# Ring attention in half units: 512 queries at a time for maxima, transposes and exponentials

## The chip, the cores and the metric

The kernel runs on one core of one Trainium2 chip. The metric is device microseconds of one execution. Five engines work side by side, each through its own queue in order: TensorE (PE, its weight loads listed as PEld), VectorE (DVE), ScalarE (ACT), GpSimd (POOL) and SyncE (SP), which issues the DMAs here. They meet only at semaphores.

## What is computed

Four sequences of 1024 tokens, 128 wide, go through six layers with residuals: a causal attention block with experts, a state-space layer, the same block again, a spectral layer, ring attention, and the spectral layer again. The change concerns ring attention alone, here called with 4 x 1024 tokens:

```python
q = (hidden_states @ w_q).reshape(b, s, HEADS, HEAD_DIM).transpose(0, 2, 1, 3)   # HEADS 16, HEAD_DIM 8
def step(carry, kv):                      # one block of 128 keys
    num, den = carry
    k_blk, v_blk = kv
    s_blk = jnp.einsum('bhqd,bhkd->bhqk', q, k_blk) * scale
    m = jnp.max(s_blk, axis=-1, keepdims=True)
    e = jnp.exp(s_blk - m)
    num = num + jnp.einsum('bhqk,bhkd->bhqd', e, v_blk)
    den = den + jnp.sum(e, axis=-1, keepdims=True)
    return ((num, den), None)
...
return num / den                          # then out @ w_o
```

Each query has one maximum per block of 128 keys and head, eight in all, and there is no correction between blocks. So all eight maxima of a query must be known before its exponentials.

## The kernel before

The two causal attentions and ring attention share one function, `attention(tag, causal, ...)`; ring attention calls it with `causal` false. After a preparation (norm, projections, parts of q and k written to DRAM and loaded back as stacks of bfloat16 parts), the work is cut into units: `U = GROUPS * B` = 16, one per sequence b and group g of four heads, each with all 1024 queries.

A unit is worked on twice. First its **scores**, 64 pieces: one piece is a matmul of 128 queries by 512 keys into one of three PSUM banks (L530), which VectorE reduces to four row maxima (L552); that frees the bank. When all 64 are in, GpSimd negates the maxima and splits them into three bfloat16 parts in five operations (L568 to L572), TensorE transposes these in eight pieces of 128 queries (L583), ScalarE copies the result to `m_t` (L593), and SyncE stores it with four DMAs, one per head, 24 rows of 1024 columns, into the rows of `q_stack` behind the parts of q (L603). A key matmul then gets score minus maximum in one go.

Second, the **key steps**: 16 of them, for two halves h of 512 queries and eight blocks kt of 128 keys. A step is two pairs of key matmuls (`st_pe`, L633), two exponentials of 1024 columns on ScalarE (L745), and the matmul with v (`weigh`, L653), which is issued one step late. Behind the last block of each half ScalarE takes the sum out of PSUM (`take`, L734), TensorE turns it (`turn_o`, L661) and VectorE divides it (`normalise_dve`, L702, L704).

`score_plan` fixes TensorE's order. The first `NS` = 64 pieces come first, then the maxima of unit 0, then `EARLY` = 24 pieces of unit 1. Within the key steps of unit u it then spreads the next 64 pieces (from 24 pieces into unit u + 1 to 24 pieces into unit u + 2), by their costs, over three places of each step: one after each pair of key matmuls, two after `weigh`. The output of unit u's first half is turned at step `O_AT` = 10, that of the second at step `LATE_O` = 2 of unit u + 1, and the maxima of unit u + 1 are transposed at the end of step `M_AT` = 12. Scores, transposes of maxima and outputs take the three banks in turn, and the plan writes down whom each use has to wait for (`take_bank`). The first key matmul of a unit waits for its four stores (`m_in`). SyncE's loop (L774 to L779) stores the maxima of unit u + 1 and then, once unit u is done, loads the stacks of the next sequence for its group with six DMAs.

Of the kernel before, what the change touches and what calls it, by code (L numbers as in the profile page):

```python
# [15 lines left out]
P = 128  # L16
D = 128
B, S = 4, 1024
# [35 lines left out]
def score_pieces(causal):  # L54


    out = []
    for s in range(HPG):
        if causal:
            out += [(s, [(qt, qt * P, P, True) for qt in range(4 * i, 4 * i + 4)]) for i in range(2)]  # L60
            out += [(s, [(qt, 0, CH, False)]) for qt in range(4, TPB)]
            out += [(s, [(3, 0, 3 * P, False)]), (s, [(7, CH, 3 * P, False)])]
            out += [(s, [(2, 0, 2 * P, False), (6, CH, 2 * P, False)]), (s, [(1, 0, P, False), (5, CH, P, False)])]
        else:
            out += [(s, [(qt, c * CH, CH, False)]) for qt in range(TPB) for c in range(CPB)]
    return out
# [10 lines left out]
def score_plan(causal, pieces, ksteps, early, units, late_o, o_at, m_at):  # L77
# [19 lines left out]
    for u in range(units):  # L97
        n = first = (u + 1) * n_s + early
        spent_s = spent_k = 0.0
        for k in range(n_k):  # L100
            for part, share in ((0, 0.25), (1, 0.25), (2, 0.5)):
                spent_k += cost_k[k] * share
                start = n
                while n < first + n_s and spent_s + cost_s[n % n_s] / 2 <= spent_k / sum(cost_k) * sum(cost_s):
                    spent_s += cost_s[n % n_s]
                    n += 1
                if (k, part) == (n_k - 1, 2):
                    n = first + n_s
                done_by[u, k, part] = (min(start, units * n_s), min(n, units * n_s))
                for m in range(*done_by[u, k, part]):  # L110
                    place("score", m)
            if u and k == late_o:
                place("output", 2 * u - 1)
            if k == o_at:
                place("output", 2 * u)
            if u < units - 1 and k == m_at:
                place("maxima", u + 1)
    place("output", 2 * units - 1)
    return done_by, banks


def macaron_kernel(nc, t, out):
    ds = bass.ds
    ctx = ExitStack()
    with ctx:
# [152 lines left out]
        def attention(tag, causal, w_names, later=()):  # L278
# [6 lines left out]
            v_stride = kv_heads * (HD + 1)  # L285
            ksteps = [(h, kt) for h in range(CPB) for kt in range(TPB) if not causal or kt < 4 * (h + 1)]
            NK = len(ksteps)
            K0 = sum(h == 0 for h, _ in ksteps)
            O_AT = K0 + 2
            LATE_O = 2  # L290
            U = GROUPS * B

            pieces = score_pieces(causal)
            NS = len(pieces)
            EARLY = 16 if causal else 24
            M_AT = 8 if causal else 12
            done_by, banks = score_plan(causal, pieces, ksteps, EARLY, U, LATE_O, O_AT, M_AT)

# [200 lines left out]


            def heads_of(g, pair, j):

                head = HPG * g + 2 * pair + j
                return head, g if causal else head
# [12 lines left out]
            def score_pe(pe, n):  # L517

                u, (s, blocks) = n // NS, pieces[n % NS]
                b, g = divmod(u, GROUPS)  # L520
                if n % NS == 0:
# [6 lines left out]
                for i, (qt, k0, w, _) in enumerate(blocks):  # L528
                    o0 = sum(x[2] for x in blocks[:i])
                    ins = pe.matmul(psum[:, bank, o0:o0 + w], q_stack[0:SROWS, head, qt * P:(qt + 1) * P],  # L530
                                    k_stack[0:SROWS, k_head, k0:k0 + w], start=not diagonal,
                                    stop=not diagonal or i == len(blocks) - 1)
# [28 lines left out]
            def maxima_pool(pool, v, link):  # L561
                link.at(4 * v)
                pool.wait_ge(score_free, (v + 1) * NS)
                pool.wait_ge(mt_full, v)
                rest = [m_rest[:, i, :] for i in range(2)]
                part = [m_part[:, :, :, i, :] for i in range(3)]
                as_parts = lambda a: a.rearrange("p (q s j) -> p q s j", q=TPB, s=HPG)
                link(pool.tensor_scalar(rest[0], m_max[:, v % 2, :], -1.0, None, ALU.mult))  # L568
                link(pool.tensor_copy(part[0], as_parts(rest[0])))
# [4 lines left out]
            def maxima_pe(pe, v):  # L574
# [6 lines left out]
                else:  # L581
                    for qt in range(TPB):
                        ins = pe.transpose(bank[0:HPG * n_m, qt * P:(qt + 1) * P],  # L583
# [3 lines left out]
            def maxima_act(act, v):  # L587
                act.wait_ge(mt_full, v + 1)
                if v >= 2:
                    act.wait_ge(m_in[(v - 2) % GROUPS], n_mdma * 16 * ((v - 2) // GROUPS + 1))  # L590
                bank = psum[:, banks["maxima", v][0], :].bitcast(BF16)
                r, n = (HPG * TPB, P) if causal else (HPG * n_m, S)
                act.activation(m_t[0:r, v % 2, 0:n], bank[0:r, 0:n], ACT.Copy).then_inc(mt_copied, 1)  # L593

            def store_maxima(sp, v):
                b, g = divmod(v, GROUPS)
                sp.wait_ge(mt_copied, v + 1)
# [3 lines left out]
                else:  # L601
                    for s in range(HPG):
                        sp.dma_start(q_stack[MROW:MROW + n_m, HPG * g + s, :], m_t[n_m * s:n_m * (s + 1), v % 2, :])\  # L603
                          .then_inc(m_in[g], 16)
# [10 lines left out]

            def span(k):
                h, kt = ksteps[k]
                off = max(0, kt * P - h * CH) if causal else 0
                return h, kt, off, causal and kt >= 4 * h

            def st_pe(pe, u, k, p):

                b, g = divmod(u, GROUPS)
                h, kt, off, _ = span(k)
                n = 2 * (NK * u + k) + p
                if k == p == 0:
                    pe.wait_ge(m_in[g], n_mdma * 16 * (b + 1))
                if n >= 2:
# [8 lines left out]
            def diagonals(n):  # L637

                own = [span(k)[3] for k in range(NK)]
                return n // NK * sum(own) + sum(own[:n % NK])  # L640

            def weigh(pe, u, k):
                b, g = divmod(u, GROUPS)
                h, kt, off, diag = span(k)
                if kt == 0:
                    pe.wait_ge(o_evac, CPB * u + h)
                pe.wait_ge(e_ready, 2 * (u * NK + k) + 2)
                if diag:
                    pe.wait_ge(diag_done, diagonals(u * NK + k) + 1)
                for s in range(HPG):  # L650
                    head = g if causal else HPG * g + s
                    v0 = b * v_seq + kt * v_stride + head * (HD + 1)
                    ins = pe.matmul(psum[32 * s:32 * s + HD + 1, PV, off:CH], v_flat[:, v0:v0 + HD + 1],  # L653
                                    e_t[:, k % 2, s, off:CH], start=kt == 0, stop=k == K0 - 1 or k == NK - 1)
                ins.then_inc(pv_done, 1)

            def turn_o(pe, u, h):
                pe.wait_ge(o_evac, CPB * u + h + 1)
                bank = take_bank(pe, "output", CPB * u + h)
                for i in range(4):  # L660
# [3 lines left out]
            def units_pe(pe):  # L664
# [10 lines left out]
                for u in range(U):  # L675
                    for k in range(NK):
# [8 lines left out]
                        if u and k == LATE_O:  # L685
                            turn_o(pe, u - 1, 1)
                        if k == O_AT:
                            turn_o(pe, u, 0)
# [5 lines left out]
            def normalise_dve(dve, u, h, link):  # L694
                b, g = divmod(u, GROUPS)
                link.at(CPB * u + h)
                dve.wait_ge(ot_full, CPB * u + h + 1)
                o = psum[:, banks["output", CPB * u + h][0], :].rearrange("p (q s d) -> p q s d", q=4, s=HPG)
                inv = work[:, 2, 16 * h:16 * h + 16].rearrange("p (q s) -> p q s", q=4)
                if u:  # L700
                    dve.wait_ge(norm_done, CPB * u + h - 1)
                link(dve.reciprocal(inv, o[:, :, :, HD]))  # L702
# [4 lines left out]
            def units_dve(dve):  # L707
# [12 lines left out]
                for u in range(U):  # L720
                    for k in range(NK):
                        for part in range(3):
                            reduces(*done_by[u, k, part])
                        if u and k == LATE_O:
                            normalise_dve(dve, u - 1, 1, olink)
                        if k == O_AT:
                            normalise_dve(dve, u, 0, olink)
                normalise_dve(dve, U - 1, 1, olink)

            def units_act(act):  # L730

                def take(u, h):
                    act.wait_ge(pv_done, u * NK + (K0, NK)[h])
                    act.activation(o_t[:, h, :], psum[:, PV, :], ACT.Copy).then_inc(o_evac, 1)  # L734

                maxima_act(act, 0)
                for u in range(U):
                    for k in range(NK):
                        h, kt, off, _ = span(k)
                        if k or u:  # L740
# [6 lines left out]
                        if u and k == 0:  # L747
                            take(u - 1, 1)
                        if k == K0:
                            take(u, 0)  # L750
# [4 lines left out]
            def units_pool(pool):  # L755
# [5 lines left out]
                for u in range(U):  # L761
                    for k in range(NK):
                        h, kt, off, diag = span(k)
                        if diag:
# [6 lines left out]
            def units_sp(sp):  # L771
# [3 lines left out]
                for u in range(U - 1):  # L775
                    store_maxima(sp, u + 1)
                    if u < U - GROUPS:
                        sp.wait_ge(pv_done, (u + 1) * NK)
                        load_stacks(sp, u // GROUPS + 1, u % GROUPS)  # L779

# [859 lines left out]
```

## Time and profile before

| | us |
|---|---|
| median of three runs | 3392.36 (3392.29 to 3392.41) |
| the profiled execution | 3389.99 |
| its span, first to last instruction | 3388.3 |
| TensorE busy in the span | 2946.0 (87%) |
| VectorE busy | 2409.9 (71%) |
| ScalarE busy | 1732.3 (51%) |
| GpSimd busy | 388.7 (11%) |
| the 16 DMA engines, mean share of all queues | 10.5% |

The busy times are those of six different stages, so their shares say little of any one. The ring stage's scores begin at 2528.7 us, and its output projection starts from 3317 us. All times below are microseconds from the start of the span. A row of the timeline is: start, length, engine, line, operation, output and input with their shapes, how often in a row, and in brackets how long the engine was idle before and what ended that. A PE row's length covers its matmuls up to the modelled end of the last; the chain of waits gives instead the time by which each moved the end.

### The profile page before, as it was taken

How to read it: one execution, taken by the hardware profiler on the slowest of the kernel's cores; microseconds unless marked ns; L12 is line 12 of the kernel's file. 1: busy time of each engine (PE TensorE's matmuls, PEld its weight loads, DVE VectorE, ACT ScalarE, POOL GpSimd, SP SyncE). 2: the span in 40 equal slices, each digit the busy share in tenths (PEclk: the TensorE clock that was granted, in tenths of full speed). 3: DMA queues.
4: the chain of work that ended last, by engine and by line, in shares of the span. 5: the costliest groups of instructions: out<-in, count | busy, mean ns of one | idle time of the engine just before them, and what ended most of it. 6: DMA issues, size and time to landing. Idle time of an engine off the chain costs nothing.

```text
span 3388.3 us, 46331 instructions
## 1 busy us (share of the span) xinstructions
PE 2946.0 (87%) x16608; PEld 1318.2 (39%) x16728; DVE 2409.9 (71%) x4819; ACT 1732.3 (51%) x2350; POOL 388.7 (11%) x503
## 2 busy tenths in 40 slices
PE   3799999799993788559999979999649999999995
PEld 1344444366651222223444436666422333333324
DVE  6888888255556999687888834555648888888854
ACT  1266666433224888225666662332123777777772
POOL 2011111100000233211111110000100000000001
PEclk8699999899996999668999989999767999999997
DMA  4210110000000000150011000000160111111001
GB/s 108 91 28 19 28 28 10 1 1 0 0 2 9 1 0 1 32 139 19 19 28 28 19 1 1 0 0 1 32 160 3 33 33 34 24 29 31 19 6 30
DMA packets 63082, 88.48 MB, mean 26 GB/s; under 512 B 10680, under 2 KB 37944, under 8 KB 62136
## 3 DMA queue, kind: packets, MB, share of 16 engines
q1 hardware_dynamic: 62888, 85.92, 10.2%
q8 instruction: 118, 1.93, 0.2%
q14 instruction: 76, 0.62, 0.1%
HBM read 59.94 MB, written 22.54 MB: 24 GB/s over the span
## 4 chain that ended last, share of the span: by engine, by line
PE 45%; DVE 6%; issue 4%; ACT 2%; SPq 1%; POOL 1%; DMA 1%; DVEq 0%; POOLq 0%; ACTq 0%
PE psum L530 11%; PE psum L653 11%; PE psum L633 10%; PE psum L826 6%; PE psum L815 3%; DVE m_max L552 2%; ACT e_t L745 2%; SPq L490 1%; DMA k_dram<-k_parts 1%; PE psum L661 1%; DVE q_stack L1348 1%; PE psum L269 1%; PE psum L997 1%; DVE h_tok L237 0%; PE psum L527 0%
## 5 line engine op out<-in xcount | busy, mean ns | idle before, releaser
L552 DVE TENSOR_REDUCE m_max<-psum 128x4 f32<-128x512 f32 (+4 forms) x2304 | 1390.8, 656 | 253.4 <-PE psum L530 241.4
L745 ACT ACTIVATE e_t<-psum 128x1024 f32<-128x1024 f32 (+3 forms) x1280 | 1076.8, 893 | 539.9 <-PE psum L633 536.8
L530 PE MATMUL psum<-k_stack,q_stack 96*128 96x512 bf16 (+3 forms) x3328 | 821.8, 323 | 38.1 <-ACT v_all L457 10.9
L633 PE MATMUL psum<-q_stack,k_stack 120*128 120x512 bf16 (+4 forms) x2560 | 660.6, 349 | 5.8 <-ACT e_t L745 4.2
L653 PE MATMUL psum<-e_t,v_all 128*9 128x512 f32 (+3 forms) x5120 | 589.3, 532 | 12.4 <-POOL e_t L768 10.9
L530 PEld LDWEIGHTS psum<-k_stack,q_stack 96*128 96x128 bf16 x3328 | 270.1, 99 | 640.5 <-DVE m_max L552 417.1
L826 PE MATMUL psum<-h_t,k_stack 128*128 128x512 f32 x1024 | 465.3, 598 | 7.9 <-DVE e_t L914 7.9
L955 ACT ACTIVATE e_t<-psum 128x512 f32<-128x512 f32 x256 | 152.0, 597 | 496.7 <-PE psum L826 496.6
L914 DVE TENSOR_TENSOR e_t<-e_t,psum 128x512 f32<-128x512 f32 x256 | 175.4, 688 | 288.2 <-ACT e_t L955 286.6
L633 PEld LDWEIGHTS psum<-q_stack,k_stack 97*128 97x128 bf16 (+1 forms) x2560 | 231.5, 98 | 226.9 <-ACT e_t L745 49.2
L815 PEld LDWEIGHTS psum<-k_stack,e_t 128*128 128x128 f32 x2048 | 247.5, 192 | 57.4 <-issue 57.4
L768 POOL TENSOR_SCALAR_AFFINE_SELECT e_t<-e_t 128x512 f32<-128x512 f32 x256 | 162.5, 635 | 925.6 <-ACT e_t L745 925.6
L826 PEld LDWEIGHTS psum<-h_t,k_stack 128*128 128x128 f32 x1024 | 186.2, 192 | 200.6 <-issue 182.7
L815 PE MATMUL psum<-k_stack,e_t 128*128 128x128 f32 x2048 | 248.0, 275 | 0.0
L653 PEld LDWEIGHTS psum<-e_t,v_all 128*9 128x9 f32 x5120 | 77.5, 88 | 225.5 <-issue 208.6
L904 DVE SCALAR_TENSOR_TENSOR moe_acc<-psum,wgt,moe_acc 128x128 f32<-128x128 f32 x448 | 126.2, 345 | 54.0 <-PE psum L815 54.0
L1348 DVE TENSOR_TENSOR_SCAN q_stack<-q_stack 128x1024 f32<-128x1024 f32 x64 | 146.6, 2291 | 0.0
L1270 PE MATMUL psum<-q_stack,ident 128*128 128x512 f32 x256 | 130.2, 632 | 0.6 <-POOL q_stack L1385 0.6
L1238 PE MATMUL psum<-k_stack 96*128 96x512 bf16 x256 | 69.1, 392 | 55.8 <-DVE q_stack L1360 44.1
L348 PE MATMUL psum<-ident,h_tok 128*128 128x128 f32 x96 | 21.4, 396 | 107.3 <-DVE h_tok L237 107.3
L1385 POOL TENSOR_TENSOR q_stack<-k_stack,q_stack 128x512 f32<-128x512 f32 x64 | 81.7, 1277 | 217.2 <-DVE q_stack L1348 199.6
L702 DVE RECIPROCAL work<-psum 128x16 f32<-128x16 f32 x96 | 23.9, 249 | 116.2 <-PE psum L661 116.2
(176 smaller groups left out, 2116.2 us busy)
## 6 DMA issues: line engine op xcount, KB each, us to landing
q_stack<-q_dram SPq DMA_DIRECT2D x144, 192.0 KB
q_dram<-q_parts SPq DMA_DIRECT2D x120, 128.0 KB, 2.4
k_stack<-k_dram SPq DMA_DIRECT2D x48, 192.0 KB
k_stack<-k_dram SPq DMA_DIRECT2D x96, 48.0 KB
k_stack<-in_w SPq DMA_DIRECT2D x2, 2048.0 KB, 8.3
k_dram<-k_parts SPq DMA_DIRECT2D x24, 128.0 KB
q_stack<-m_t SPq DMA_DIRECT2D x64, 48.0 KB
q_stack<-in_zero_rows SPq DMA_DIRECT2D x3, 768.0 KB
```

Of the source, the lines that this page charges most:

```text
L530: ins = pe.matmul(psum[:, bank, o0:o0 + w], q_stack[0:SROWS, head, qt * P:(qt + 1) * P], k_stack[0:SROWS, k_head, k0:k0 + w], start=not di ...
L552: dve.tensor_reduce(dst, src, AX.X, ALU.max).then_inc(score_free, 1)
L633: ins = pe.matmul(psum[:, 3 + 2 * p + j, off:CH], k_stack[0:rows, k_head, kt * P:(kt + 1) * P], q_stack[0:rows, head, q0:(h + 1) * CH], st ...
L653: ins = pe.matmul(psum[32 * s:32 * s + HD + 1, PV, off:CH], v_flat[:, v0:v0 + HD + 1], e_t[:, k % 2, s, off:CH], start=kt == 0, stop=k == ...
L745: act.activation(e_t[:, k % 2, 2 * p:2 * p + 2, off:CH], psum[:, 3 + 2 * p:5 + 2 * p, off:CH], ACT.Exp).then_inc(e_ready, 1)
L768: pool.affine_select(square, square, pattern=[[0, HPG], [1, P]], compare_op=ALU.is_ge, fill=0.0, base=0, channel_multiplier=-1).then_inc(d ...
L815: ins = pe.matmul(psum[:, 7 * (n % 2), i * P:(i + 1) * P], gbuf[:, n % 2, k, i * P:(i + 1) * P], w2[:, e, k, :], start=k == 0, stop=k == 1)
L826: ins = pe.matmul(psum[:, 3 + 2 * k + half, :], w13[:, e, f0:f0 + P], h_t[:, c * CH:(c + 1) * CH], start=True, stop=True)
L914: dve.tensor_tensor(gbuf[:, n % 2, k, :], silu[:, k, :], psum[:, 4 + 2 * k, :], ALU.mult)\
L955: act.activation(silu[:, k, :], psum[:, 3 + 2 * k, :], ACT.Silu).then_inc(silu_ready, 1)
L1270: ins = pe.matmul(psum[:, 6 + c, :], ident[:, :], hc[:, i % 2, c * CH:(c + 1) * CH], start=n == 0, stop=last(i))
L1348: dve.tensor_tensor_scan(h_st[:, i % 2, :], d_a[:, i % 2, :], u_in[:, i % 2, :], 0.0, ALU.mult, ALU.add).then_inc(scan_done, 1)
```

## The change

In ring attention a unit becomes a half unit: one sequence, one group of four heads and 512 queries (`PARTS` = 2, `QT` = 4 blocks of 128 queries). There are then 32 units of 32 score pieces and eight key steps, with one output each. `EARLY` goes from 24 to 16 pieces and `M_AT` from step 12 of 16 to step 5 of 8. GpSimd's operations take 128 columns in place of 256, the transposes are four, ScalarE copies 512 columns, and each of the four stores writes 24 rows of 512 columns, one half of the rows. The stacks of the next sequence are loaded behind the second half unit of a group. Each unit has one output, turned at step 2 of the next. The causal attentions keep their numbers.

```diff
@@ score_pieces
-            out += [(s, [(qt, c * CH, CH, False)]) for qt in range(TPB) for c in range(CPB)]
+            out += [(s, [(qt, c * CH, CH, False)]) for qt in range(TPB // 2) for c in range(CPB)]
@@ score_plan
             if u and k == late_o:
-                place("output", 2 * u - 1)
-            if k == o_at:
+                place("output", 2 * u - 1 if causal else u - 1)
+            if causal and k == o_at:
                 place("output", 2 * u)
...
-    place("output", 2 * units - 1)
+    place("output", 2 * units - 1 if causal else units - 1)
@@ attention
-            ksteps = [(h, kt) for h in range(CPB) for kt in range(TPB) if not causal or kt < 4 * (h + 1)]
+            if causal:
+                ksteps = [(h, kt) for h in range(CPB) for kt in range(4 * (h + 1))]
+            else:
+                ksteps = [(0, kt) for kt in range(TPB)]
             NK = len(ksteps)
-            K0 = sum(h == 0 for h, _ in ksteps)
+            K0 = 4
...
-            U = GROUPS * B
+            PARTS = 1 if causal else CPB
+            QT = TPB // PARTS
+            U = GROUPS * B * PARTS
...
-            EARLY = 16 if causal else 24
-            M_AT = 8 if causal else 12
+            EARLY = 16
+            M_AT = 8 if causal else 5
...
+            def unit(u):
+
+                v, part = divmod(u, PARTS)
+                return divmod(v, GROUPS) + (part,)
+
+            def output(u, h):
+
+                return CPB * u + h if causal else u
+
+            def last_half(u):
+                return 1 if causal else unit(u)[2]
+
+            def m_count(v):
+
+                b, g, part = unit(v)
+                return n_mdma * 16 * (b * PARTS + part + 1)
@@ score_pe
-                    ins = pe.matmul(psum[:, bank, o0:o0 + w], q_stack[0:SROWS, head, qt * P:(qt + 1) * P],
+                    q0 = (QT * part + qt) * P
+                    ins = pe.matmul(psum[:, bank, o0:o0 + w], q_stack[0:SROWS, head, q0:q0 + P],
@@ maxima_pool
+                n = QT * HPG * TPB
+                rest = [m_rest[:, i, 0:n] for i in range(2)]
+                part = [m_part[:, 0:QT, :, i, :] for i in range(3)]
...
@@ maxima_pe
-                    for qt in range(TPB):
+                    for qt in range(QT):
@@ maxima_act
-                    act.wait_ge(m_in[(v - 2) % GROUPS], n_mdma * 16 * ((v - 2) // GROUPS + 1))
+                    act.wait_ge(m_in[unit(v - 2)[1]], m_count(v - 2))
...
-                r, n = (HPG * TPB, P) if causal else (HPG * n_m, S)
+                r, n = (HPG * TPB, P) if causal else (HPG * n_m, CH)
@@ store_maxima
-                        sp.dma_start(q_stack[MROW:MROW + n_m, HPG * g + s, :], m_t[n_m * s:n_m * (s + 1), v % 2, :])\
+                        sp.dma_start(q_stack[MROW:MROW + n_m, HPG * g + s, part * CH:(part + 1) * CH],
+                                     m_t[n_m * s:n_m * (s + 1), v % 2, 0:CH])\
@@ st_pe
-                    pe.wait_ge(m_in[g], n_mdma * 16 * (b + 1))
+                    pe.wait_ge(m_in[g], m_count(u))
@@ units_pe
-                            turn_o(pe, u - 1, 1)
-                        if k == O_AT:
+                            turn_o(pe, u - 1, last_half(u - 1))
+                        if causal and k == O_AT:
                             turn_o(pe, u, 0)
@@ units_act
                         if u and k == 0:
-                            take(u - 1, 1)
-                        if k == K0:
+                            take(u - 1, last_half(u - 1))
+                        if causal and k == K0:
                             take(u, 0)
@@ units_sp
-                    if u < U - GROUPS:
+                    b, g, part = unit(u)
+                    if b < B - 1 and part == PARTS - 1:
                         sp.wait_ge(pv_done, (u + 1) * NK)
-                        load_stacks(sp, u // GROUPS + 1, u % GROUPS)
+                        load_stacks(sp, b + 1, g)
```

## Rows read from the trace of the kernel before

**Rows 1.** Busy us and instructions per engine in three stretches, PEclk, DMA share, GB/s.

```profile
2528.00:2587.00 59.00, 51.34 (x95) 9.79 (x95) 52.80 (x89) 3.45 (x4) 2.99 (x5) 0.51 0.14 37
2587.00:3266.00 679.00, 679.00 (x3963) 211.37 (x3963) 596.98 (x994) 480.66 (x511) 41.74 (x70) 1.00 0.12 26
3266.00:3317.00 51.00, 47.69 (x294) 10.14 (x292) 2.82 (x8) 44.71 (x48) 2.98 (x5) 1.00 0.02 5
```

**Rows 2.** Chain that ended last, 2520 to 2600: start, us, what.

```profile
2523.61 2.37 DMA k_dram<-k_parts
...
2530.99 38.28 DVE m_max L552 x64
2572.69 1.10 PE psum L583 x8
...
2574.89 12.76 PE psum L530 x22
```

**Rows 3.** Chain, 2755 to 2785: its shares by line, then two pieces.

```profile
by line: PE psum L530 34.2%; PE psum L653 34.0%; PE psum L633 28.9%; PE psum L661 2.9%; PE psum L583 1.5%
...
2758.51 0.44 PE psum L661 x4
...
2764.58 0.45 PE psum L583 x8
```

**Rows 4.** Timeline, 2739 to 2767: exponentials, a take, the maxima step.

```profile
2739.32 1.94 ACT L745 ACTIVATE e_t<-psum 128x1024 f32<-128x1024 f32 x2 [0.88 <-PE psum L633]
...
2742.14 1.94 ACT L745 ACTIVATE e_t<-psum 128x1024 f32<-128x1024 f32 x2 [0.88 <-PE psum L633]
...
2752.41 0.61 ACT L734 ACTIVATE o_t<-psum 128x512 f32<-128x512 f32 x1
...
2764.42 0.61 PE L583 MATMUL psum<-ident_b,m_part 128*96 128x128 bf16 x8
...
2764.87 0.60 PE L633 MATMUL psum<-q_stack,k_stack 120*128 120x512 bf16 x2
2765.07 1.02 ACT L593 ACTIVATE m_t<-psum 96x1024 bf16<-96x1024 bf16 x1 [0.83 <-PE psum L583]
...
2766.11 3.02 SPq L603 DMA_DIRECT2D q_stack<-m_t  x4
```

**Rows 5.** Timeline of GpSimd: first operation of three units, the outer two 12 apart.

```profile
2664.10 0.85 POOL L568 TENSOR_SCALAR m_rest<-m_max 128x256 f32<-128x256 f32 x1 [43.12 <-DVE m_max L552]
...
2756.89 0.85 POOL L568 TENSOR_SCALAR m_rest<-m_max 128x256 f32<-128x256 f32 x1 [43.12 <-DVE m_max L552]
...
3220.86 0.85 POOL L568 TENSOR_SCALAR m_rest<-m_max 128x256 f32<-128x256 f32 x1 [43.12 <-DVE m_max L552]
```

**Rows 6.** Timeline of ScalarE in the last part.

```profile
3266.59 1.94 ACT L745 ACTIVATE e_t<-psum 128x1024 f32<-128x1024 f32 x2 [0.88 <-PE psum L633]
...
3282.57 3.85 ACT L745 ACTIVATE e_t<-psum 128x1024 f32<-128x1024 f32 x4
...
3299.95 3.85 ACT L745 ACTIVATE e_t<-psum 128x1024 f32<-128x1024 f32 x4
```

**Rows 7.** Timeline of VectorE behind the first unit's scores.

```profile
2574.25 14.54 DVE L552 TENSOR_REDUCE m_max<-psum 128x4 f32<-128x512 f32 x24 [4.99 <-PE psum L530]
```

**Rows 8.** Groups by line and shape: count | busy us, mean ns | idle before.

```profile
L1385 POOL TENSOR_TENSOR q_stack<-k_stack,q_stack 128x512 f32<-128x512 f32 x64 | 81.7, 1277 | 217.2 <-DVE q_stack L1348 199.6 <-ACT k_stack L1306 17.6
...
L570 POOL TENSOR_TENSOR m_rest<-m_rest,m_part 128x256 f32<-128x256 f32 x16 | 10.7, 671 | 1.4
```

**Rows 9.** DMA view, 2766 to 2772: GB/s in 40 slices of 0.15 us.

```profile
GB/s 0 0 0 0 0 0 0 0 109 41 137 137 14 0 0 164 150 14 0 0 164 150 14 0 0 164 150 14 0 0 0 0 0 0 0 0 0 0 0 0
```

**Rows 10.** Stretches of 1 us behind a load of stacks (issued at 2775.82), columns as in group 1.

```profile
2783.00:2784.00 1.00, 1.00 (x8) 0.21 (x9) 0.96 (x4) 1.00 (x2) 0.00 (x0) 1.00 0.66 127
2784.00:2785.00 1.00, 1.00 (x10) 0.21 (x3) 0.73 (x2) 0.84 (x1) 0.00 (x0) 1.00 0.03 4
```

**Rows 11.** Issues of the stores of maxima: ns minimum/median/maximum, first and last start.

```profile
L603 SPq DMA_DIRECT2D q_stack<-m_t x64: 713/714/1482, 2574.9 to 3276.5; - x64
```

More of the change, by code:

```diff
@@ L519, in score_pe @@
                 u, (s, blocks) = n // NS, pieces[n % NS]
-                b, g = divmod(u, GROUPS)
+                b, g, part = unit(u)
                 if n % NS == 0:
@@ L564, in maxima_pool @@
                 pool.wait_ge(mt_full, v)
[L565 to L568, printed above, removed]
+                n = QT * HPG * TPB
+                rest = [m_rest[:, i, 0:n] for i in range(2)]
+                part = [m_part[:, 0:QT, :, i, :] for i in range(3)]
+                as_parts = lambda a: a.rearrange("p (q s j) -> p q s j", q=QT, s=HPG)
+                link(pool.tensor_scalar(rest[0], m_max[:, v % 2, 0:n], -1.0, None, ALU.mult))
                 link(pool.tensor_copy(part[0], as_parts(rest[0])))
@@ L589, in maxima_act @@
                 if v >= 2:
-                    act.wait_ge(m_in[(v - 2) % GROUPS], n_mdma * 16 * ((v - 2) // GROUPS + 1))
+                    act.wait_ge(m_in[unit(v - 2)[1]], m_count(v - 2))
                 bank = psum[:, banks["maxima", v][0], :].bitcast(BF16)
-                r, n = (HPG * TPB, P) if causal else (HPG * n_m, S)
+                r, n = (HPG * TPB, P) if causal else (HPG * n_m, CH)
                 act.activation(m_t[0:r, v % 2, 0:n], bank[0:r, 0:n], ACT.Copy).then_inc(mt_copied, 1)
             def store_maxima(sp, v):
-                b, g = divmod(v, GROUPS)
+                b, g, part = unit(v)
                 sp.wait_ge(mt_copied, v + 1)
@@ L614, in load_stacks, with span @@
                                  .rearrange("h i d t -> (i d) h t")).then_inc(stack_in[g], 16)
-            def span(k):
+            def span(u, k):
                 h, kt = ksteps[k]
                 off = max(0, kt * P - h * CH) if causal else 0
-                return h, kt, off, causal and kt >= 4 * h
+                return h + unit(u)[2], kt, off, causal and kt >= 4 * h
             def st_pe(pe, u, k, p):
-                b, g = divmod(u, GROUPS)
-                h, kt, off, _ = span(k)
+                b, g, _ = unit(u)
+                h, kt, off, _ = span(u, k)
                 n = 2 * (NK * u + k) + p
                 if k == p == 0:
-                    pe.wait_ge(m_in[g], n_mdma * 16 * (b + 1))
+                    pe.wait_ge(m_in[g], m_count(u))
                 if n >= 2:
@@ L637, in diagonals @@
             def diagonals(n):
-                own = [span(k)[3] for k in range(NK)]
+                own = [span(0, k)[3] for k in range(NK)]
                 return n // NK * sum(own) + sum(own[:n % NK])
             def weigh(pe, u, k):
-                b, g = divmod(u, GROUPS)
-                h, kt, off, diag = span(k)
+                b, g, _ = unit(u)
+                h, kt, off, diag = span(u, k)
                 if kt == 0:
-                    pe.wait_ge(o_evac, CPB * u + h)
+                    pe.wait_ge(o_evac, output(u, h))
                 pe.wait_ge(e_ready, 2 * (u * NK + k) + 2)
@@ L653, in weigh @@
                     ins = pe.matmul(psum[32 * s:32 * s + HD + 1, PV, off:CH], v_flat[:, v0:v0 + HD + 1],
-                                    e_t[:, k % 2, s, off:CH], start=kt == 0, stop=k == K0 - 1 or k == NK - 1)
+                                    e_t[:, k % 2, s, off:CH], start=kt == 0,
+                                    stop=k == NK - 1 or causal and k == K0 - 1)
                 ins.then_inc(pv_done, 1)
             def turn_o(pe, u, h):
-                pe.wait_ge(o_evac, CPB * u + h + 1)
-                bank = take_bank(pe, "output", CPB * u + h)
+                pe.wait_ge(o_evac, output(u, h) + 1)
+                bank = take_bank(pe, "output", output(u, h))
                 for i in range(4):
@@ L694, in normalise_dve @@
             def normalise_dve(dve, u, h, link):
[L695 to L698, printed above, removed]
+                b, g, _ = unit(u)
+                n = output(u, h)
+                link.at(n)
+                dve.wait_ge(ot_full, n + 1)
+                o = psum[:, banks["output", n][0], :].rearrange("p (q s d) -> p q s d", q=4, s=HPG)
                 inv = work[:, 2, 16 * h:16 * h + 16].rearrange("p (q s) -> p q s", q=4)
-                if u:
-                    dve.wait_ge(norm_done, CPB * u + h - 1)
+                if n >= 2:
+                    dve.wait_ge(norm_done, n - 1)
                 link(dve.reciprocal(inv, o[:, :, :, HD]))
@@ L724, in units_dve @@
                         if u and k == LATE_O:
-                            normalise_dve(dve, u - 1, 1, olink)
-                        if k == O_AT:
+                            normalise_dve(dve, u - 1, last_half(u - 1), olink)
+                        if causal and k == O_AT:
                             normalise_dve(dve, u, 0, olink)
@@ L732, in take @@
                 def take(u, h):
-                    act.wait_ge(pv_done, u * NK + (K0, NK)[h])
+                    act.wait_ge(pv_done, u * NK + (K0 if causal and h == 0 else NK))
                     act.activation(o_t[:, h, :], psum[:, PV, :], ACT.Copy).then_inc(o_evac, 1)
@@ L738, in units_act @@
                     for k in range(NK):
-                        h, kt, off, _ = span(k)
+                        h, kt, off, _ = span(u, k)
                         if k or u:
@@ L762, in units_pool @@
                     for k in range(NK):
-                        h, kt, off, diag = span(k)
+                        h, kt, off, diag = span(u, k)
                         if diag:
@@ L776, in units_sp @@
                     store_maxima(sp, u + 1)
-                    if u < U - GROUPS:
+                    b, g, part = unit(u)
+                    if b < B - 1 and part == PARTS - 1:
                         sp.wait_ge(pv_done, (u + 1) * NK)
-                        load_stacks(sp, u // GROUPS + 1, u % GROUPS)
+                        load_stacks(sp, b + 1, g)
             return ((prep_pe, units_pe), (prep_dve, units_dve), (prep_act, units_act), (prep_pool, units_pool),
```

## The prediction, made before the changed kernel was run

> **What bounds the kernel now.** I read the ring stage by stretches first, since the change touches nothing else [rows 1]. It has three parts. From 2528 to 2587 us only scores and row maxima run: TensorE's granted clock is 0.51 and VectorE is busy for 52.8 of 59 us. From 2587 to 3266 TensorE is busy all 679 us at clock 1.00, while VectorE has 82 us left over and ScalarE 198. From 3266 to 3317 no scores are left, and ScalarE and TensorE share the time. So the same work has another price in each part, and what moves from one to another changes its price. Then the chain that ended last: in the first part it is 64 reductions in one piece, later the transposes of the maxima and 22 scores [rows 2]; in the middle it is TensorE alone [rows 3].
>
> **Unit prices.** A score piece of the first part costs 38.28/64 = 0.598 us [rows 2]: TensorE has three score banks and waits for VectorE to free one. A scored key step of the middle costs 2.82 us, from one pair of exponentials to the next (2739.32 to 2742.14) [rows 4]. A step with an output transpose adds 0.44, the time of its four transposes; the step with the maxima adds 0.45, that of its eight [rows 3]. Check: 16 x 2.82 + 2 x 0.44 + 0.45 = 46.45, and the trace has (3220.86 - 2664.10)/12 = 46.40 us per unit [rows 5]. A bare key step of the last part costs 17.38/8 = 2.17 us with its share of output work (3282.57 to 3299.95, eight steps apart) [rows 6].
>
> **What moves.** Before, 64 + 24 = 88 pieces stand ahead of the first key step; after, 32 + 16 = 48. Before, the last score piece falls 40 pieces into unit 14 of 0 to 15, which leaves 6 + 16 = 22 bare steps; after, it falls 16 pieces into unit 30 of 0 to 31, which leaves 4 + 8 = 12. So 40 pieces and 10 bare steps leave the two ends and become 10 more scored steps in the middle. The order within a step (1, 1 and 2 pieces around the matmuls) comes out of the planner unchanged, as all costs of this stage are equal.
>
> First part. The 40 pieces save 40 x 0.598 = 23.9 us. Then come the first unit's maxima, which nothing covers: VectorE is idle for 4.99 us there [rows 7], 3.4 of them between the last reduction (2530.99 + 38.28) and the transposes at 2572.69 [rows 2]. These are GpSimd's five operations, which get half the elements. Its subtraction takes 671 ns on 256 columns and 1277 on 512; a line through these gives 368 at 128 [rows 8], and the chain would fall by some 1.3. The bounds are 0 and half of it (1.7); I take 1.3, by the rows of the same operation. Eight transposes in 1.10 us at the low clock become four, 0.5 saved [rows 2]. Together 23.9 + 1.3 + 0.5 = **25.7 us less**.
>
> Middle. Before: 14 units of 46.40, ten steps and an output, 649.6 + 28.6 = 678.2 us; the trace has 679. After: a half unit is eight steps, one output and four transposes, half of 46.40, which is 23.20; 30 of them, four steps and an output give 696.0 + 11.7 = 707.7. **29.5 us more.** Here four transposes twice cost what eight cost once, since the excess of the output step, too, is just its transposes' time [rows 3]. If the 0.45 were a disturbance of fixed size, each half unit would pay it whole and the sum rise by 31 x 0.22 = 6.9 us. The bounds are thus 0 and 6.9, and I take 0.
>
> Last part. Before, it starts with step 10 of unit 14 (exponentials at 3266.59); unit 15's step 1 has its own at 3282.57 and its step 9 at 3299.95 [rows 6]. From step 9 on, the rest matches what follows step 1 of the new last half unit. Ahead of that stood 15.98 us (seven steps) and 17.38 (eight); after, five steps remain (four of unit 30, one of unit 31): 5 x 2.17, with 0.4 for a maxima copy on ScalarE's way, are 11.2. So 15.98 + 17.38 - 11.2 = **22.2 us less**. As bare steps are shorter, the wait for the last store (below) shows here; I add 0.5.
>
> **The sum.** -25.7 + 29.5 - 22.2 + 0.5 = -17.9 us. The profiled execution took 3389.99 us (span 3388.3), 2.4 below the median of the runs; 17.9 off it is 3372.1, and off the median of 3392.36 it is **3374.5 us**.
>
> **What is costed at nothing, and its cover.** The maxima of a half unit travel from the last reduction to that half unit's first key matmul in less time than before.
>
> (a) GpSimd starts at 2756.89 [rows 5] and TensorE comes to the transposes at 2764.42 [rows 4], 7.5 us later, with three steps and an output transpose between them. After, it is one step and that output less, 7.5 - 2.82 - 0.44 = 4.3, for a chain of 3.3 us even if no operation shrinks. Cover: 1.0, or 2.3 with the line above.
>
> (b) The store. Count from the start of the transposes, 2764.42 [rows 4]. They are over by 0.61, ScalarE's copy runs from 0.65 for 1.02 us, the four stores are issued in 3.02 us, the last of them 2.3 after the first, and their data moves until 2770.15, which is 4.05 after the first issue [rows 4, 9]. After: transposes over by 0.39, a copy of 0.6 (ScalarE takes 0.61 for 512 columns [rows 4]; bounds 0.5 and 1.02), first issue at 1.05, data down by 5.1. The first key matmul comes at 0.23 + 2 x 2.82 = 5.87, its weight load some 0.2 earlier; today it comes at 8.9. Cover: 0.6 us. Counted another way, a store to DRAM in this stage landed 2.37 us after its issue began [rows 2], which makes 1.05 + 2.3 + 2.37 = 5.7: cover none. I take the first, as it is the same store in the same place, and keep the second for the range. All of TensorE's queue stands behind that wait, and ScalarE and VectorE behind TensorE. The Trainium skill, page DMA: Bandwidth & Descriptors, section Anatomy of one DMA, speaks against splitting a store: a DMA has a fixed part of about 2.0 us whatever its size. By that, an estimate, the fourth store lands at 1.05 + 2.3 + 2.06 = 5.4, and the cover would be 0.3 with the same sum.
>
> (c) SyncE. The next batch's loads are issued at a unit's end and have moved their data by 2784 [rows 10], 11 us after that unit's first key matmul (2764.87 + 3 x 2.82 [rows 4]). The next store is issued six steps or 17 us after that matmul (13 steps before), so it doesn't queue behind them. (d) ScalarE's 16 more copies cost 16 x 0.18 = 3 us of its 198 free. (e) VectorE's four reductions of 0.598 fit into a step of 2.82 as before.
>
> **The rivals.** A: the store lands late in every half unit, and TensorE waits there. For: a cover of 0.6 us by one row and none by another; nothing else has so little. Against: today's data is down 5.7 us after the transposes start, and transposes and copy both shorten. 0.3 us late costs 31 x 0.3 = 9 us: 3384. B, the slower side: a store into half of a row is dearer to issue. One of the 64 stores took 1.48 us, not 0.71 [rows 11]. At 1.48 each, the last is issued 4.6 after the first, not 2.3; the half unit then waits some 1.7 us: 31 x 1.7 - 17.9 is 35 us slower, 3427. It decides from 17.9/31 = 0.58 us of waiting, thus from issues of about 1.1 us. Against: 63 of 64 were near 0.71, and fewer bytes are no reason for more. C: the maxima step is a disturbance of fixed size, 6.9 us more: 3381. D: something else than the scores sets the first key step, so the first part gains nothing: 29.5 - 22.2 + 0.5 is 8 us slower, 3400. The candidate is unit 0's own store; but it would be issued near 2553.5 and down by 2558, while its key matmul is due at 2561 (2587 - 25.7).
>
> **How the numbers follow.** Forecast 0.73, with a range of its own from 3371 to 3379 (GpSimd's chain unshrunk, the last store, a us or two in the stage behind). A 0.13, C 0.07, B 0.04, D 0.03. A measurement of this kernel can tell about 0.2%, 6.8 us, from no change. Faster by more: the forecast, C and most of A, 0.89; within: the rest of A, 0.04; slower: B and D, 0.07. The range, 3368 to 3384, takes in C and A up to 0.3 us per half unit; B, D, the rest of A and a tail of the forecast stay out, no more than 2 in 10.
>
> **What would show it.** The first key matmul 26 us closer to the first score; GpSimd's chains 23.2 us apart; 12 steps behind the last score; the ring stage 18 us shorter and all else unmoved. Half units of 23.4 us or more mean A or C: A if TensorE idles ahead of a half unit's first key matmul, C if the excess stands at the maxima step. A later first key matmul means D.

## The result and the profile after

| | before | after |
|---|---|---|
| median of six runs, us | 3392.06 | 3377.69 |
| ratio of after to before, 95% interval | | 0.9963 (0.9953 to 0.9973) |
| span of the profiled execution | 3388.3 | 3374.7 |
| ring stage, first score to last output transpose | 788.2 | 773.8 |
| of it: to the first key matmul | 58.8 | 33.3 |
| then to the first bare step's exponentials | 679.1 | 711.8 |
| then to the last output transpose | 50.3 | 28.7 |

The change saves 14.4 us, 0.4%. The forecast was 17.9 less, at 3374.5, with a range from 3368 to 3384. In the profiles the ring stage is 14.3 us shorter and the rest of the kernel 0.7 us longer.

Stretches of the changed kernel, which answer to [rows 1] (busy us and instructions of PE, PEld, DVE, ACT and POOL, then the granted clock, DMA share, GB/s):

```profile
2529.00:2562.60 33.60, 27.86 (x52) 5.31 (x53) 28.84 (x49) 3.02 (x4) 1.98 (x5) 0.51 0.23 62
2562.60:3274.00 711.40, 711.14 (x4137) 218.83 (x4138) 621.20 (x1037) 502.70 (x548) 58.76 (x150) 1.00 0.11 25
3274.00:3304.00 30.00, 26.89 (x166) 5.71 (x163) 1.84 (x4) 24.68 (x27) 1.96 (x5) 1.00 0.02 4
```

The two ends shrank and the middle grew. Each part is still of the same kind: low clock and a busy VectorE, then TensorE without a pause at clock 1.00, then ScalarE and TensorE by turns. The chain's two long pieces in the first part, which answer to [rows 2], are 32 reductions at the old 0.598 us each, and 16 scores:

```profile
2531.98 19.14 DVE m_max L575 x32
2554.19 8.99 PE psum L553 x16
```

The ends of the three parts come from the timeline. In the kernel before:

```profile
2528.69 0.81 PE L530 MATMUL psum<-k_stack,q_stack 96*128 96x512 bf16 x3 [2.49 <-DVE work L410]
2587.45 1.06 PE L633 MATMUL psum<-q_stack,k_stack 120*128 120x512 bf16 x2
3316.84 0.66 PE L661 MATMUL psum<-ident,o_t 128*128 128x128 f32 x4 [0.72 <-ACT o_t L734]
```

In the changed kernel, with VectorE's idle time of [rows 7] and the first exponentials of the bare part:

```profile
2529.68 1.44 PE L553 MATMUL psum<-k_stack,q_stack 96*128 96x512 bf16 x3 [2.41 <-DVE work L415]
2554.66 9.66 DVE L575 TENSOR_REDUCE m_max<-psum 128x4 f32<-128x512 f32 x16 [3.54 <-PE psum L553]
2562.98 1.06 PE L658 MATMUL psum<-q_stack,k_stack 120*128 120x512 bf16 x2
3274.80 3.88 ACT L772 ACTIVATE e_t<-psum 128x1024 f32<-128x1024 f32 x4 [0.88 <-PE psum L658]
3303.51 0.66 PE L687 MATMUL psum<-ident,o_t 128*128 128x128 f32 x4 [0.72 <-ACT o_t L761]
```

So the parts moved by -25.5, +32.7 and -21.5 us, against -25.7, +29.5 and -21.7 in the forecast (its 0.5 for the last store put into the last part). The middle alone is off, by 3.2. Two neighbouring half units on GpSimd, to set beside [rows 5]:

```profile
3228.90 0.53 POOL L592 TENSOR_SCALAR m_rest<-m_max 128x128 f32<-128x128 f32 x1 [21.03 <-DVE m_max L575]
3252.18 0.53 POOL L592 TENSOR_SCALAR m_rest<-m_max 128x128 f32<-128x128 f32 x1 [21.03 <-DVE m_max L575]
```

A half unit takes 23.28 us, not the 23.20 of half a whole one. The chain through a maxima step shows where the 0.08 lies: not in the four transposes, but in the score piece behind the next pair of key matmuls.

```profile
2835.15 0.22 PE psum L553
...
2837.53 0.23 PE psum L607 x4
2837.75 0.43 PE psum L658 x2
2838.19 0.30 PE psum L553
```

In the step before, that piece advances the end by 0.22 us, here by 0.30. In the kernel before, behind eight transposes, it was 0.22 as in any step (at 2765.47). On the timeline of another such step its weight load waits for VectorE:

```profile
3256.45 0.39 PE L607 MATMUL psum<-ident_b,m_part 128*96 128x128 bf16 x4
3256.88 0.59 ACT L617 ACTIVATE m_t<-psum 96x512 bf16<-96x512 bf16 x1 [0.61 <-PE psum L607]
3257.18 0.10 PEld L553 LDWEIGHTS psum<-k_stack,q_stack 96*128 96x128 bf16 x1 [0.40 <-DVE m_max L575]
3257.50 2.98 SPq L627 DMA_DIRECT2D q_stack<-m_t  x4
```

The transposes have taken the third bank, so this piece needs the bank of the step's next-to-last score, which VectorE has not yet reduced. With eight transposes TensorE arrives 0.22 us later, and the bank is free. Scores stand behind the maxima in 30 half units (in the last of the 31 maxima steps none are left), and 30 by 0.08 are 2.5 us of the 3.2. One half unit took 0.4 us more, 23.72 (2762.81 to 2786.53): TensorE waited 0.3 us there for the last of the four stores, which took 2.97 us from its issue to the release; ahead of the last half unit, shown below, that was 1.9. The last 0.3 us are not taken apart.

The store is the other thing to look at. The last half unit's first key matmul does wait for it, 0.78 us, since bare steps are shorter:

```profile
3279.38 2.98 SPq L627 DMA_DIRECT2D q_stack<-m_t  x4
3283.61 0.55 PEld L658 LDWEIGHTS psum<-q_stack,k_stack 120*128 120x128 bf16 x4 [1.71 <-DMA q_stack<-m_t]
3283.62 1.04 PE L658 MATMUL psum<-q_stack,k_stack 120*128 120x512 bf16 x4 [0.78 <-DMA q_stack<-m_t]
```

The wait ends 4.23 us after the first issue. In the middle, with a first issue at 3257.50, the store would by this be in at 3261.73, and the weights for the next half unit's first key matmul are loaded at 3262.18. That is a cover of 0.45 us, an estimate from these rows.

### The profile page after: what moved, and what is told of

It is laid out like the page before. It is cut to its first block, busy times and chain, and to the rows that moved or that the text cites. A ratio compares the mean times of both kernels' runs of the same rounds, so it can differ in the third digit from the quotient of the medians.

```text
span 3374.7 us, 46707 instructions
## 1 busy us (share of the span) xinstructions
PE 2950.0 (87%) x16728; PEld 1315.7 (39%) x16728; DVE 2407.9 (71%) x4819; ACT 1733.6 (51%) x2366; POOL 403.7 (12%) x583
## 4 chain that ended last, share of the span: by engine, by line
PE 46%; DVE 6%; issue 3%; ACT 2%; SPq 2%; DMA 1%; POOL 1%; DVEq 0%; POOLq 0%; ACTq 0%
PE psum L553 11%; PE psum L678 11%; PE psum L658 10%; PE psum L854 6%; PE psum L843 3%; DVE m_max L575 1%; ACT e_t L772 1%; PE psum L549 1%; PE psum L687 1%; SPq L495 1%; DMA k_dram<-k_parts 1%; DVE q_stack L1376 1%; PE psum L269 1%; PE psum L1025 1%; DVE h_tok L237 1%
## 5 line engine op out<-in xcount | busy, mean ns | idle before, releaser
L553 PE MATMUL psum<-k_stack,q_stack 96*128 96x512 bf16 (+3 forms) x3328 | 812.6, 320 | 10.7 <-DVE m_max L575 6.4
L549 PE MATMUL psum<-mask_s,ident_b 128*128 128x512 bf16 x256 | 105.2, 411 | 10.8 <-ACT v_all L462 10.3
```

What stands on the lines that cost most here:

```text
L549: pe.matmul(psum[:, bank, :], ident_b[:, :], mask_s[:, :], start=True, stop=False)
```

## The experiments

The theory after the result: the whole gain comes from the ends, 40 score pieces and 10 bare key steps that moved into the middle, and 2.5 us of it are given back by the bank behind the maxima. Rivals: that smaller maxima, copies and stores gain by themselves; that a maxima step costs a fixed disturbance; and that the store is what limits.

**The old ends with half units.**

```diff
-            EARLY = 16
+            EARLY = 16 if causal else 56
```

> The changed kernel, half units and all, but with 56 pieces ahead instead of 16: 32 + 56 = 88 pieces ahead of the first key step and 6 + 16 = 22 bare key steps behind the last score, the ends of the kernel before. Theory, that only the ends bring the gain: 40 x 0.598 = 23.9 us more ahead, and by the two traces 21.5 more behind and 32.7 less 2.9 (the waits behind the maxima, which stay) = 29.8 less in between, 15.6 in sum: 3393, about the kernel before. Rival, that smaller maxima, copies and stores help by themselves: clearly below, towards 3378.

Measured: 3395.1 us, ratio to the kernel before 1.0010 (1.0001 to 1.0020), 2 us above what was expected. Nothing is left of the gain when the ends are put back, and the rest of the change costs some 4 us, 2.5 of them by the bank: these half units take 23.28 us too, with 0.30 us for that piece. The ring stage takes 792.1 us in the profile, 3.9 more than before.

**Shorter ends with whole units**, in the kernel before:

```diff
-            EARLY = 16 if causal else 24
-            M_AT = 8 if causal else 12
+            EARLY = 16
+            M_AT = 8 if causal else 13
```

> The kernel before, whole units, with 16 pieces ahead instead of 24 and the maxima transposed at step 13 instead of 12, so one part of the change alone. Theory of the ends: 8 pieces less in the first part (8 x 0.598 = 4.8 us), two more scored steps (5.6) and two bare ones less (4.3) give 3.5 us less. The store has a step less, too: with the copy at its old length it is due at 5.87 us after the transposes start and lands at 1.69 + 4.23 = 5.92, so up to 0.1 us per unit is lost: 3388.5 to 3390. Rival, that only halving the maxima brings the gain: 3392, no change.

Measured: 3394.1 us, ratio 1.0009 (0.9999 to 1.0019): no gain, and the number was missed by 4 to 6 us. The first part did shrink as priced: 54.0 us against 58.8. But a whole unit's copy and transposes leave the store no time. These waits stand in front of key matmuls (us in total, times, longest; PEld's also hold what TensorE still had running):

```profile
PEld psum L633 <- DMA q_stack<-m_t: 9.4, 15, 1.9
PE psum L633 <- DMA q_stack<-m_t: 2.8, 3, 1.1
```

All 15 later units wait. Most lose under 0.1 us, but two units came 47.7 and 47.3 us behind the one before instead of 46.4; the 14 distances between units add up to 3.0 us more than 14 x 46.40. In the last unit TensorE waits 0.42 us for GpSimd's maxima and 0.94 us for the store, too; the rest of the miss is not taken apart. So with these numbers of pieces and steps nothing was gained in whole units, as the store had no cover left. Whether another choice would do better was not tried.

**More pieces ahead.**

```diff
-            EARLY = 16
+            EARLY = 16 if causal else 24
```

> The changed kernel with 24 pieces ahead instead of 16, nothing else. Theory of the ends: 8 pieces more at 0.598 (4.8 us), two scored steps less (5.6 us), two bare ones more (4.3 us): 3.5 us more, 3381; first part 38.1 us from the first score to the first key matmul instead of 33.3. Rival, that the ends don't set the time: 3377.7 as the changed kernel.

Measured: 3380.8 us, ratio 0.9969 (0.9958 to 0.9981), 3.1 above the changed kernel, where 3.5 was expected. The first part takes 38.1 us, as said; the stage grows by 2.4 us in the profile.

**The store, one step later.**

```diff
-            M_AT = 8 if causal else 5
+            M_AT = 8 if causal else 6
```

> The changed kernel with the maxima at step 6 of 8 instead of 5, so the store has one key step less. In the changed kernel's trace the first store is issued 1.06 us after the transposes start, lands some 4.2 us later, and the key matmul's weights are loaded at 5.7: cover 0.45. Theory: without one step of 2.82 the first key matmul of each half unit waits 2.4 us, 31 x 2.4 = 73 us more, 3451, half units 25.6 us apart. Rival, that the store has ample cover and the wait would not show: 3378, 23.3 apart.

Measured: 3488.6 us in one run, 111 above the changed kernel, not 73. TensorE waits 2.0 us a time, near the 2.4 that were expected (a step less the cover). The rest is its clock. GpSimd's first operations of three half units in a row:

```profile
2575.37 0.53 POOL L592 TENSOR_SCALAR m_rest<-m_max 128x128 f32<-128x128 f32 x1 [23.61 <-DVE m_max L575]
2600.82 0.53 POOL L592 TENSOR_SCALAR m_rest<-m_max 128x128 f32<-128x128 f32 x1 [23.20 <-DVE m_max L575]
2627.84 0.53 POOL L592 TENSOR_SCALAR m_rest<-m_max 128x128 f32<-128x128 f32 x1 [24.76 <-DVE m_max L575]
```

They are 25.45 and 27.02 us apart, with nearly the same wait in each:

```profile
2587.75 0.61 PE L658 MATMUL psum<-q_stack,k_stack 120*128 120x512 bf16 x2 [2.00 <-DMA q_stack<-m_t]
...
2613.19 0.60 PE L658 MATMUL psum<-q_stack,k_stack 120*128 120x512 bf16 x2 [1.99 <-DMA q_stack<-m_t]
```

The stretches behind these two waits, columns as in the stretches of the section on the result:

```profile
2587.70:2589.70 2.00, 1.95 (x14) 0.62 (x14) 1.09 (x2) 1.25 (x2) 0.00 (x0) 1.00 0.00 0
2589.70:2591.70 2.00, 2.00 (x16) 0.70 (x8) 1.39 (x3) 1.61 (x3) 0.00 (x0) 1.00 0.00 0
2613.20:2615.20 2.00, 2.00 (x10) 0.62 (x14) 0.91 (x2) 1.31 (x2) 0.00 (x0) 0.76 0.00 0
2615.20:2617.20 2.00, 2.00 (x10) 0.22 (x3) 0.47 (x1) 0.99 (x2) 0.00 (x0) 0.50 0.00 0
```

Behind the first wait the granted clock stays at 1.00 (2.4 GHz); behind the second it falls to 0.50 (1.2 GHz), and the half unit loses another 1.6 us. Of 30 distances in this run four were near 25.5, the other 26 were 27.0 or more. Why the clock stayed up behind four of the waits is not shown. So the store does not limit the changed kernel, as it has cover, but it is an edge: one step later costs more than seven times the gain.

**The store, one step earlier.**

```diff
-            EARLY = 16
-            M_AT = 8 if causal else 5
+            EARLY = 16 if causal else 20
+            M_AT = 8 if causal else 4
```

> The changed kernel with 20 pieces ahead and the maxima at step 4 of 8 instead of 16 and 5: the store gets one key step more. Theory: four more pieces in the first part, one scored step less, one bare step more, 2.4 - 2.8 + 2.2 = 1.8 us more; the waits for a store (0.8 us ahead of the last half unit, 0.3 once) go: 3378.4. No key matmul waits for a store any more. Rival, that waits for stores cost more than the profile shows: below 3377.

Measured: 3377.3 us, ratio 0.9957 (0.9942 to 0.9972), beside 3377.7 for the changed kernel. No key matmul waits for a store in its profile, and the stage takes 773.3 us. Nothing points to waits for stores that cost more than the profile shows, but the four times lie between 3375.4 and 3378.9, so neither the forecast of 0.7 more nor a small gain can be told from no change.

**The bank behind the maxima.** First with the four transposes done twice, which brings TensorE to the next score piece 0.22 us later:

```diff
-                    for qt in range(QT):
+                    for qt in [*range(QT), *range(QT)]:
```

> The changed kernel with each half unit's four maxima transposes done twice (the same values once more). The changed kernel's half unit is 23.28 us, 0.08 above half of a whole unit. Theory, that the score piece behind the maxima waits 0.08 us for its bank: four more transposes hide that wait, and the half unit takes 23.28 + 0.225 - 0.08 = 23.43 us, 4.5 us more in all, 3382. Rival, that a maxima step has a fixed disturbance besides its transposes: 23.51, 7 us more, 3385.

Measured: 3383.5 us in one run. Two half units in a row:

```profile
3233.31 0.53 POOL L592 TENSOR_SCALAR m_rest<-m_max 128x128 f32<-128x128 f32 x1 [21.16 <-DVE m_max L575]
3256.73 0.53 POOL L592 TENSOR_SCALAR m_rest<-m_max 128x128 f32<-128x128 f32 x1 [21.16 <-DVE m_max L575]
```

The half unit takes 23.42 us: the doubled transposes add 0.14, not their own 0.23, and so hide the wait. A fixed disturbance would have given 23.51. On the chain the piece behind them is back at 0.22:

```profile
3261.17 0.45 PE psum L607 x8
...
3262.05 0.22 PE psum L553
```

Second, the transposes ahead of their step's last two score pieces, in the plan and in TensorE's program alike:

```diff
+                        if not causal and u < U - 1 and k == M_AT:
+                            maxima_pe(pe, u + 1)
                         for n in range(*done_by[u, k, 2]):
                             score_pe(pe, n)
...
-                        if u < U - 1 and k == M_AT:
+                        if causal and u < U - 1 and k == M_AT:
                             maxima_pe(pe, u + 1)
```

> The changed kernel with the maxima transposes of a half unit ahead of their step's last two score pieces instead of behind them. Theory, that the piece behind the maxima waits for VectorE to free its bank: the bank that this piece takes is now that of the transposes, which the copy frees some 1.0 us after they start, when TensorE wants it at 1.09, so the wait goes: half unit 23.20 instead of 23.28, 31 x 0.08 = 2.5 us less. The store starts 0.43 us earlier, so the wait of 0.8 us ahead of the last half unit halves: 3374.5 to 3375. Rival, a fixed disturbance: half unit 23.28, 3377.5.

Measured: 3377.5 us, ratio 0.9959 (0.9945 to 0.9973), beside 3377.7 for the changed kernel; the gain of 2.5 us doesn't show in the median. In the profile the half unit takes 23.23 us, so two thirds of the excess are gone. On the chain the piece behind the next pair of key matmuls (L660) no longer takes 0.30:

```profile
2835.81 0.35 PE psum L609 x4
2836.17 0.43 PE psum L555 x2
2836.60 0.43 PE psum L660 x2
2837.03 0.22 PE psum L555
```

The weight load of a score piece now waits for ScalarE's copy to free the bank:

```profile
PEld psum L555 <- ACT m_t L619: 10.0, 31, 0.7
```

By the chain above that wait doesn't move the end, so what is left of the excess, 0.02 us, has no cause shown. The stage is 1.5 us shorter than in the changed kernel's first profile, and 2.0 shorter than in that of the run beside it. The wait ahead of the last half unit stays at 0.8 us instead of halving, and the number was not reached.

**The same with two pieces less ahead.**

```diff
-            EARLY = 16
+            EARLY = 16 if causal else 14
```

> The same as the run before, and 14 pieces ahead instead of 16. Two pieces less in the first part (1.2 us), half a scored step more (1.4), half a bare one less (1.1): 0.9 us less, 3373.7. GpSimd's chain has about 0.4 us of cover left; where that is gone, each half unit waits and the time is above that of the run before.

Measured: 3372.9 us, ratio 0.9947 (0.9933 to 0.9961), the best here: 4.8 us below the changed kernel beside it and 18.7 below the kernel before. It is 4.6 below the run before, with 16 pieces, where 0.9 was forecast, and the profiles of these two differ by 1.7 us in the stage; so that 3373.7 was nearly met is in part luck. GpSimd's chain still ends in time: it is over at 2716.33, and TensorE comes to the transposes at 2716.70.

```profile
2715.90 0.43 POOL L598 TENSOR_TENSOR m_part<-m_rest,m_part 128x128 bf16<-128x128 f32 x1
2716.70 0.28 PEld L609 LDWEIGHTS psum<-ident_b,m_part 128*96 128x96 bf16 x4 [0.86 <-POOL m_part L598]
```

The stage takes 770.7 us, 3.2 below the changed kernel's first profile and 3.7 below that of the run beside it. The remaining 1 us of the 4.8 lies outside the stage and was not explained.

**The changed kernel again**, beside these last runs:

> The changed kernel once more, beside the runs below: 3377.7 by all theories.

Measured: 3377.7 us, ratio 0.9960 (0.9946 to 0.9974).

## Why the prediction was right, and where it was off

The prediction held in direction and in its main mechanism, and the time came out 3.2 us above the forecast; one term of its sum was too small.

- **What moves** held: 40 pieces and 10 steps. With the ends put back, the gain is gone, and 3395.1 was measured.
- **First part**: -25.5 against -25.7. The 40 pieces were exact. The first unit's maxima saved 1.45 us (4.99 to 3.54) against 1.8: GpSimd's five operations fell by 1.0 against 1.3, as the subtraction takes 426 ns on 128 columns, where the line through 256 and 512 gave 368.
- **Middle**: +32.7 against +29.5. This is the step that failed: "The bounds are thus 0 and 6.9, and I take 0." The four transposes do cost only their own 0.23 us. But with fewer of them TensorE comes sooner to the score piece behind, which waits 0.08 us for its bank: 2.5 us in sum, shown by the doubled transposes (0.14 more, not 0.23) and by the moved ones (0.22 on the chain in place of 0.30). It is 30 and not 31 steps, as the last has no scores behind it. The prediction saw the three banks in the first part and did not follow them through the maxima step, where the transposes take one of them.
- **Last part**: -21.5 against -21.7, the wait for the last store included (0.78 us measured, 0.5 allowed).
- **The store**: said to have 0.6 us of cover, it has 0.45. The data is down 4.9 us after the transposes start, not 5.1, but TensorE goes on only about 0.4 us behind it: the wait ended 4.23 us after the first issue, which is 5.3 us after the transposes started. Rival A was thus 0.45 us away, and one half unit of the middle did wait. The estimate by the Trainium skill's page DMA: Bandwidth & Descriptors, section Anatomy of one DMA (a fixed part of about 2.0 us for each, 5.4 us in all) came nearest. That section describes DMAs which GpSimd issues, though, and these come from SyncE, so the agreement is in part luck. Here the last of the four stores was in 1.9 us after its issue began, against 2.06 in that estimate.
- **Rival A's price** was too low for longer waits: 0.3 us of lateness was priced at 0.3, but with a wait of 2.0 us most half units took 3.8 us more (27.1 against 23.28), as the clock falls behind it. **Rival B** did not occur: the median issue stayed at 714 ns. **C** did not occur as a fixed disturbance; in its place, at the maxima step, stood the wait for a bank, of about a third of its price. **D** did not occur.
- **GpSimd's cover**, the loads on SyncE and ScalarE's extra copies held: none of them shows a wait in the middle.

## What to carry to other kernels

In a pipeline whose first and last stretches run on one engine each, count the pieces of work in these stretches and price them where they stand and where they will go; a finer unit can gain by shortening both ends, and the middle pays much of it back (here 32.7 of 47.0 us). When a step in a tightly packed rotation of buffers gets shorter, follow each buffer around once: a producer that arrives sooner may only wait for the consumer. Before moving a store nearer to its reader, measure issue to release of the waiter, not to the last byte, and leave a margin, since a stall can cost TensorE its clock too, as it did here behind most waits of 2.0 us.

## What was not expected of the hardware

In the run with the store one step later, a wait of about 2.0 us on TensorE was followed by a granted clock of 0.50 (1.2 GHz) in 26 of 30 half units and by 1.00 (2.4 GHz) in four, with the same program in each; where it fell, 1.6 us were lost on top of the wait. And between the last data of a store and the release of the matmul that waits for it lay about 0.4 us: in the same run the first issue was at 2583.50, the last data moved until about 2587.35, and the weights were loaded at 2587.74.
